# Last feed-forward: weights rounded one stage earlier, the gate's table loaded at the head, x clipped on GpSimd

## What was changed

The maxima, scales and rounding of the last feed-forward's weights move to VectorE's stream in the last group of the third feed-forward, behind its chunks 4, 5, 6 and 9; scales and rounded weights are kept in two tensors made before that stage. In the last feed-forward TensorE transposes all rounded weights ahead of spreading the largest |x|, ScalarE copies them, then runs a Silu on two elements per partition, and only then scales the first group's x. VectorE clips x of the first group alone; GpSimd clips groups 1 to 7, each as soon as it is scaled and its buffer is free.

```diff
--- before.py
+++ after.py
@@ -2585,6 +2585,8 @@
+        wq = sb("wq", [P, ints.CH * P])
+        w3 = [core.w(name).rearrange("p (c d) -> p c d", c=ints.CH) for name in ("l3_g", "l3_u")] + [core.w("l3_d")]
@@ -2794,6 +2797,34 @@
+                def weight_scales():
+                    ch = Chain(dve, ints.scaled, -1, 5)
+                    dve.wait_ge(core.w_loaded[7], 16)
+                    dve.wait_ge(ints.cleared, 1)
+                    for k in range(2):
+                        ch.link(nc.vector.tensor_reduce(ints.wsc[:, 0, 3 * k:3 * k + 3], w3[k], AX.X, ALU.max,
+                                                        apply_absolute_value=True))
+                    ch.link(nc.vector.tensor_reduce(ints.wsc[:, 0, 6:7], w3[2], AX.X, ALU.max, apply_absolute_value=True))
+                    ch.link(nc.vector.tensor_scalar(ints.wsc[:, 1, 0:7], ints.wsc[:, 0, 0:7], 1.0 / ints.QMAX, 1e-30,
+                                                    ALU.mult, ALU.max))
+                    ch.link(nc.vector.reciprocal(ints.wsc[:, 2, 0:7], ints.wsc[:, 1, 0:7]))
+                    ch.done()
+
+                def round_weights(k):
+                    n = ints.I if k == 2 else ints.CH * P
+                    ch = Chain(dve, ints.scaled, 4 + 3 * k, 3)
+                    if k < 2:
+                        for c in range(ints.CH):
+                            ins = nc.vector.tensor_scalar(wq[:, c * P:(c + 1) * P], w3[k][:, c, :],
+                                                          ints.wsc[:, 2, 3 * k + c:3 * k + c + 1], ints.MAGIC,
+                                                          ALU.mult, ALU.add)
+                    else:
+                        ins = nc.vector.tensor_scalar(wq[:, 0:n], w3[2], ints.wsc[:, 2, 6:7], ints.MAGIC, ALU.mult, ALU.add)
+                    ch.link(ins)
+                    ch.link(nc.vector.tensor_scalar(wq[:, 0:n], wq[:, 0:n], ints.MAGIC, ints.QMAX, ALU.subtract, ALU.min))
+                    ch.link(nc.vector.tensor_scalar(ints.wq_bf[:, k, 0:n], wq[:, 0:n], -ints.QMAX - 1.0, None, ALU.max))
+                    ch.done()
@@ -2819,6 +2850,11 @@
+                    if g == GROUPS - 1:
+                        if c == 4:
+                            weight_scales()
+                        if c in (5, 6, 9):
+                            round_weights((5, 6, 9).index(c))
@@ -2828,14 +2864,24 @@
+class Integers:
+
+
     QMAX = 127.0
     MAGIC = 1.5 * 2.0 ** 23
+    I, CH = 352, 3
+
+    def __init__(self, core, ctx):
+        self.wsc = core.sb(ctx, "int_scales", [P, 3, 8])
+        self.wq_bf = core.sb(ctx, "int_weights", [P, 3, self.CH * P], BF16)
+        self.cleared, self.scaled = core.sem("int_weights_cleared"), core.sem("int_weights_scaled")
...
+def l3_ffn(core, nc, out, ints):
+
+
+    CH, QMAX, MAGIC = ints.CH, ints.QMAX, ints.MAGIC
+    wsc, wq_bf = ints.wsc, ints.wq_bf
@@ -2903,7 +2948,14 @@
                 nc.gpsimd.memset(magic[:, 1:2], -MAGIC).then_inc(consts_ready, 1)
-                nc.gpsimd.memset(wq_bf[:, 2, I:CH * P], 0.0).then_inc(consts_ready, 1)
+                for g in range(1, GROUPS):
+                    pool.wait_ge(x_scaled, count(g + 1))
+                    nc.gpsimd.tensor_scalar(xr[:, g % 2, :], xr[:, g % 2, :], MAGIC + QMAX, MAGIC - QMAX - 1.0,
+                                            ALU.min, ALU.max).then_inc(x_clipped, 1)
+                    pool.wait_ge(x_clipped, count(g))
+                    after(pool, gu_done, (g - 1) * CH)
+                    nc.gpsimd.tensor_scalar(xq[:, g % 2, :], xr[:, g % 2, :], MAGIC, None, ALU.subtract)\
+                        .then_inc(xq_ready, 1)
@@ -2912,17 +2964,19 @@
-                pe.wait_ge(consts_ready, count(4))
-                spread_max_tensor(pe, 0)
+                pe.wait_ge(consts_ready, count(3))
                 for k in range(3):
-                    pe.wait_ge(wq_ready, count(k + 1))
                     for c in range(CH):
                         ins = nc.tensor.transpose(wbank[k][:, c * P:(c + 1) * P], wq_bf[:, k, c * P:(c + 1) * P],
                                                   core.ident_bf[:, :])
                     ins.then_inc(wt_done, 1)
+                spread_max_tensor(pe, 0)
                 pe.wait_ge(wT_ready, count(3))
                 for g in range(GROUPS):
-                    pe.wait_ge(xq_ready, count(g + 1))
+                    if g == 0:
+                        pe.wait_ge(x0_ready, count(1))
+                    else:
+                        pe.wait_ge(xq_ready, count(g))
@@ -2949,7 +3003,10 @@
             def _(act):
                 def scale_x(g):
-                    after(act, xq_ready, g - 1)
+                    if g == 2:
+                        act.wait_ge(x0_ready, count(1))
+                    elif g > 2:
+                        act.wait_ge(xq_ready, count(g - 2))
                     nc.scalar.activation(xr[:, g % 2, :], core.xnT[:, cols(g)], ACT.Identity,
                                          bias=magic[:, 0:1], scale=sc[:, RX:RX + 1]).then_inc(x_scaled, 1)
-                act.wait_ge(consts_ready, count(4))
+                act.wait_ge(consts_ready, count(3))
                 nc.scalar.activation(sig[:, :], clips, ACT.Tanh, scale=0.5).then_inc(sig_ready, 1)
-                act.wait_ge(scales_ready, count(1))
-                scale_x(0)
                 for k in range(3):
                     act.wait_ge(wt_done, count(k + 1))
                     nc.scalar.activation(wT[:, k, :], wbank[k][:, 0:CH * P], ACT.Copy).then_inc(wT_ready, 1)
+                nc.scalar.activation(sc[:, 16:18], clips, ACT.Silu).then_inc(gate_loaded, 1)
+                act.wait_ge(scales_ready, count(1))
+                scale_x(0)
@@ -3000,52 +3058,29 @@
-                def clip_x(g):
-                    dve.wait_ge(x_scaled, count(g + 1))
-                    nc.vector.tensor_scalar(xr[:, g % 2, :], xr[:, g % 2, :], MAGIC + QMAX, MAGIC - QMAX - 1.0,
-                                            ALU.min, ALU.max).then_inc(x_clipped, 1)
-                    dve.wait_ge(x_clipped, count(g + 1))
-                    after(dve, gu_done, (g - 1) * CH)
-                    nc.vector.tensor_scalar(xq[:, g % 2, :], xr[:, g % 2, :], MAGIC, None, ALU.subtract)\
-                        .then_inc(xq_ready, 1)
+                def clip_first_x():
+                    dve.wait_ge(x_scaled, count(1))
+                    nc.vector.tensor_scalar(xr[:, 0, :], xr[:, 0, :], MAGIC + QMAX, MAGIC - QMAX - 1.0, ALU.min, ALU.max)\
+                        .then_inc(x0_clipped, 1)
+                    dve.wait_ge(x0_clipped, count(1))
+                    nc.vector.tensor_scalar(xq[:, 0, :], xr[:, 0, :], MAGIC, None, ALU.subtract).then_inc(x0_ready, 1)
 
                 nc.vector.tensor_reduce(mx[:, 0:1], core.x_max[:, :], AX.X, ALU.max)\
                     .then_inc(mx_ready, 1)
-                dve.wait_ge(core.w_loaded[7], 16)
-                ch.link(nc.vector.tensor_reduce(wsc[:, 0, 0:3], wgu[0], AX.X, ALU.max, apply_absolute_value=True))
-                ch.link(nc.vector.tensor_reduce(wsc[:, 0, 3:6], wgu[1], AX.X, ALU.max, apply_absolute_value=True))
                 own_max(0)
-                ch.link(nc.vector.tensor_reduce(wsc[:, 0, 6:7], wd, AX.X, ALU.max, apply_absolute_value=True))
-                ch.link(nc.vector.tensor_scalar(wsc[:, 1, 0:7], wsc[:, 0, 0:7], 1.0 / QMAX, 1e-30, ALU.mult, ALU.max))
-                ch.link(nc.vector.reciprocal(wsc[:, 2, 0:7], wsc[:, 1, 0:7]))
                 dve.wait_ge(sig_ready, count(1))
                 ch.link(nc.vector.tensor_scalar(sig[:, :], sig[:, :], 0.5, 0.5, ALU.mult, ALU.add))
                 spread_max(0)
                 ch.link(nc.vector.tensor_scalar(sc[:, SG:SG + 3], wsc[:, 1, 0:3], sc[:, SX:SX + 1], None, ALU.mult))
                 nc.vector.tensor_scalar(sc[:, SU:SU + 3], wsc[:, 1, 3:6], sc[:, SX:SX + 1], None, ALU.mult)\
                     .then_inc(scales_ready, 1)
-                dve.wait_ge(consts_ready, count(4))
-                for k, n in ((0, CH * P), (1, CH * P), (2, I)):
-                    if k < 2:
-                        for c in range(CH):
-                            ins = nc.vector.tensor_scalar(wq[:, k, c * P:(c + 1) * P], wgu[k][:, c, :],
-                                                          wsc[:, 2, 3 * k + c:3 * k + c + 1], MAGIC, ALU.mult, ALU.add)
-                    else:
-                        ins = nc.vector.tensor_scalar(wq[:, 2, 0:I], wd, wsc[:, 2, 6:7], MAGIC, ALU.mult, ALU.add)
-                    ch.link(ins)
-                    ch.link(nc.vector.tensor_scalar(wq[:, k, 0:n], wq[:, k, 0:n], MAGIC, QMAX, ALU.subtract, ALU.min))
-                    nc.vector.tensor_scalar(wq_bf[:, k, 0:n], wq[:, k, 0:n], -QMAX - 1.0, None, ALU.max)\
-                        .then_inc(wq_ready, 1)
-                    if k == 0:
-                        clip_x(0)
+                clip_first_x()
...
```

(26 more changed lines are left out.)

## The computation

```python
def _L3_ffn_ref(x, clip_x, clip_down, w_gate, w_up, w_down):
    QMAX = 127.0

    def _act_fake_quant(x, clip_factor):
        scale = jax.nn.sigmoid(clip_factor) * jnp.max(jnp.abs(x)) / QMAX
        return jnp.clip(_ste_round(x / scale), -QMAX - 1.0, QMAX) * scale

    def _weight_fake_quant(w):
        scale = jnp.max(jnp.abs(w), axis=1, keepdims=True) / QMAX
        return jnp.clip(_ste_round(w / scale), -QMAX - 1.0, QMAX) * scale
    xq = _act_fake_quant(x, clip_x[0])
    gate = jnp.einsum('bsh,ih->bsi', xq, _weight_fake_quant(w_gate))
    up = jnp.einsum('bsh,ih->bsi', xq, _weight_fake_quant(w_up))
    h = _act_fake_quant(jax.nn.silu(gate) * up, clip_down[0])
    return jnp.einsum('bsi,hi->bsh', h, _weight_fake_quant(w_down))
...
x = x + jnp.tanh(g_ffn[2]) * _L2_ffn_ref(_layernorm(x, axis=-1), ...)
x = x + jnp.tanh(g_xattn[3]) * _L3_xattn_ref(ctx_1024, ctx_1024, _layernorm(x, axis=-1), mask_Bx1xSxS2_ik1, L3_xattn_Wo, L3_xattn_bo)
x = x + jnp.tanh(g_ffn[3]) * _L3_ffn_ref(_layernorm(x, axis=-1), L3_ffn_clip_x, L3_ffn_clip_down, L3_ffn_w_gate, L3_ffn_w_up, L3_ffn_w_down)
```

## The kernel as it stood

| | |
|---|---|
| median of 3 runs | 2257.86 us (2257.61 to 2265.45) |
| the profiled execution: its time, its span | 2260.06 us, 2258.3 us |
| busy over the span | PE 87%, DVE 71%, ACT 37%, POOL 27% |
| third feed-forward, 1959 to 1992 us | PE busy 33.00 us, DVE 20.59, granted clock 1.00 |
| head of the last feed-forward, 2177 to 2190 us | PE busy 5.10 us, DVE 8.27, ACT 5.24, granted clock 0.51 |
| its gate stage, 2190 to 2228 us | PE busy 21.03 us, DVE 37.15, ACT 19.72, POOL 0.00, granted clock 0.54 |
| its down stage, 2228 to 2258 us | PE busy 15.30 us, DVE 22.25, ACT 17.20, POOL 6.83, granted clock 0.73 |
| GpSimd's scaling of a 128x512 float32 tile (down stage, L2910), 8 times | 0.696 us shortest, 0.700 median, 1.333 longest |

### One profiled run, no edit

The page is one execution under the profiler, slowest core; times in us unless marked ns, Lnnn a source line. Parts: engine busy times, 40 slices in busy tenths (PEclk is TensorE's granted clock), DMA queues, the critical chain, the costliest instruction groups (busy, mean ns, idle before and its releaser), DMA issues. The chain is left out here.

```text
span 2258.3 us, 39842 instructions
## 1 busy us (share of the span) xinstructions
PE 1974.6 (87%) x13315; PEld 1117.7 (49%) x13315; DVE 1605.5 (71%) x3311; ACT 827.6 (37%) x1471; POOL 613.5 (27%) x849
## 2 busy tenths in 40 slices
PE   4659999999999879999999989968878999978855
PEld 2634444444444436666666654435553444435531
DVE  4767877877777757777767757757864666657768
ACT  3622112112201116666666653313332222224445
POOL 4541111201210125555455535432210000022201
PEclk8559999999999989999999999989988999999966
DMA  4403203203203231111111110000003442400001
GB/s 109 155 4 76 58 20 75 57 19 75 57 20 74 58 127 36 34 36 33 33 33 33 34 25 0 1 10 13 13 6 92 106 116 59 116 10 16 10 1 37
DMA packets 129710, 106.41 MB, mean 47 GB/s; under 512 B 93352, under 2 KB 111656, under 8 KB 125104
## 3 DMA queue, kind: packets, MB, share of 16 engines
q1 hardware_dynamic: 129584, 104.83, 18.9%
HBM read 80.85 MB, written 2.97 MB: 37 GB/s over the span
## 5 line engine op out<-in xcount | busy, mean ns | idle before, releaser
L1021 PE MATMUL l0f_acc<-l0f_z,w_all 128*128 128x512 f32 x512 | 228.7, 608 | 15.0 <-DVE l0f_z L1229 15.0
L916 POOL TENSOR_TENSOR l0f_v<-l0f_val,l0f_top 64x256 f32<-64x256 f32 x128 | 78.4, 612 | 488.1 <-DVE l0f_val L1191 479.5
L970 PE MATMUL l0f_work<-w_all,l0f_xs 128*128 128x512 f32 x384 | 183.5, 600 | 15.3 <-DVE l0f_val L1186 14.6
L1021 PEld LDWEIGHTS l0f_acc<-l0f_z,w_all 128*128 128x128 f32 x512 | 99.1, 195 | 144.0 <-issue 123.6
L241 POOL TENSOR_SCALAR var_eps<-mean_var 128x4 f32<-128x4 f32 (+1 forms) x64 | 14.6, 229 | 453.9 <-DVE mean_var L225 452.0
L1191 DVE COPY_PREDICATED l0f_val<-l0f_oh,l0f_work 128x512 f32<-128x512 int32 x160 | 116.7, 729 | 23.7 <-PE l0f_work L970 7.5
L2789 DVE TENSOR_TENSOR l2f_hu<-l2f_act_g,l2f_pu 128x512 f32<-128x512 f32 x104 | 71.1, 684 | 68.1 <-ACT l2f_act_g L2715 66.8
L1687 DVE TENSOR_REDUCE l1x_ms_k<-l1x_sq_k 128x8 f32<-128x512 f32 x64 | 43.9, 686 | 103.2 <-ACT l1x_sq_k L1573 103.2
L2715 ACT ACTIVATE l2f_act_g<-l2f_pg 128x512 f32<-128x512 f32 x104 | 61.5, 594 | 149.4 <-PE l2f_pu L2656 137.5
L2664 PE MATMUL l2f_acc<-l2f_hid,w_all 128*128 128x512 f32 x208 | 107.4, 598 | 10.0 <-DVE l2f_hid L2795 10.0
L970 PEld LDWEIGHTS l0f_work<-w_all,l0f_xs 128*128 128x128 f32 x384 | 66.1, 189 | 88.2 <-issue 31.3
(11 more groups left out here) (392 smaller groups left out, 4635.3 us busy)
## 6 DMA issues: line engine op xcount, KB each, us to landing
l0f_first_mask<-onehots SPq DMA_DIRECT2D x32, 512.0 KB, 5.7
w_all<-onehots SPq DMA_DIRECT2D x32, 512.0 KB, 11.8
l1x_v<-l1x_vr SPq DMA_DIRECT2D x256, 64.0 KB, 2.1
w_all<-combination SPq DMA_DIRECT2D x40, 256.0 KB, 5.1
w_all<-in_weights SPq DMA_DIRECT2D x1, 4640.0 KB, 17.0
l0x_m_b<-running_max SPq DMA_DIRECT2D x16, 256.0 KB, 4.5
w_all<-combination SPq DMA_DIRECT2D x16, 224.0 KB, 4.4
w_all<-combination SPq DMA_DIRECT2D x16, 192.0 KB, 4.1
```

Of the source, the lines that this page charges most:

```text
L916: nc.gpsimd.tensor_tensor(v2[a * SEQ:(a + 1) * SEQ, t % 2, b, :, :], val[r, t % 2, :, :].rearrange("p (c a) k -> p c a k", a=2)[:, :, a, : ...
L970: nc.tensor.matmul(value_banks[e % 3][:, :], xs[:, t * P:(t + 1) * P], ve[:, e, :], start=True, stop=True).then_inc(ve_done, 1)
L1021: nc.tensor.matmul(acc[:, :], oe[:, n % E, n // E, :], z[:, n % Z, :], start=(n == 0), stop=(n == C * E - 1)).then_inc(acc_done, 1)
```

## Expected

VectorE was taken to bound the kernel where the change acts; 4.75 us (gate stage) plus 4.25 us (head), at cost 0 in the third feed-forward, gave 9.0 us saved, 0.40%: 2248.9 us, range 2246.0 to 2253.0.

## On the chip

About level: a run takes 0.47% less time than it did.

The changed kernel takes 2248.48 us (median of 6 runs, 2246.95 to 2255.69) beside 2260.64 us for the kernel before (6 runs, 2257.61 to 2265.45). The ratio is 0.9953 with a 95% interval of 0.994 to 0.9965: 10.6 us less, with an interval of 7.9 to 13.6. (The two medians themselves differ by 12.16 us, inside that interval.) The forecast was 2248.9 us.

What follows compares the result with a forecast made beforehand.

Steps and rivals of the forecast that it cites:

- Gate stage: Last feed-forward: both clips of x leave VectorE, a group falls to 4.14 us, seven periods from 33.73 to 28.98: 4.75 us saved.
- GpSimd's pace: Gate stage: GpSimd needs two operations of about 0.70 us a group, inside the 4.14 us period even if they double.
- 18.6 us loss that was feared: Gate stage: GpSimd's fourteen clips, 1.33 us each, hold VectorE up, giving 2267.5 us; chance of slower 0.05.
- Head: Start of last feed-forward: first product 3.6 us behind first scaling, not 8.40; scaling slips to 2182.1 from 2181.55; 4.25 us saved.
- The table load: Head: 1.28 us, counted between first scaling and first product before; afterwards it ends near 2181.7, just hidden.
- Third feed-forward: Its last group: about 6 us of VectorE's work move into 12.4 us of its idle time, TensorE never waits; cost 0.

## Review

### Why the prediction was right

The main cause of the measured 10.6 us (0.47%, interval 7.9 to 13.6) is that VectorE was relieved in two places of the last feed-forward where it sets the pace: 4.68 us in the gate stage (from its first product to the maximum over all groups) and 4.36 us in the head (the part ahead of that product), 9.04 us by the traces. The forecast was 4.75 and 4.25, 9.0 us. Another 1.06 us in the trace go with TensorE's clock at the very end, and were not forecast.

- **Gate stage: 4.75 us forecast, 4.68 measured.** The reading was that VectorE never idles there, so that two clips of about 0.4 us each, taken from it, come off each of seven periods. The seven periods went from 33.73 to 29.05 us together, 0.67 us less each. With the clips put back on VectorE the stage took 37.91 us (37.90 before), and with the clips alone on GpSimd 33.23 (33.22 with the whole change). So this gain hangs on the clips and on nothing else.
- **GpSimd's pace: mis-sized, without effect.** Two operations of 0.70 us were assumed, from a GpSimd operation on the same shape with float32 output. The clip takes 0.615 us, but the one that writes bf16 takes 1.49, so 2.1 us a group instead of 1.4. The forecast held because the margin was checked against twice the assumed cost, 2.8 us, and a group has 4.14. GpSimd did not hold VectorE up: product and reduction still took 1.38 us together, so the 18.6 us loss that was feared did not come. By the Trainium skill, GPSIMD Engine Reference, section Key points, the two engines contend when VectorE runs in a two-port mode or has two inputs in SBUF. This trace agrees as far as it goes: the product reads one input from PSUM, the reduction has one input, and the pair kept its 1.38 us; which mode they ran in no view shows.
- **Head: 4.25 us forecast, 4.36 measured.** Without the rounding between them, the first product follows the first scaling by 3.65 us (3.6 forecast, 8.40 before). The scaling itself slipped, behind nine transposes, from 3.73 to 4.12 us behind the stage's start: 0.39 us, where 0.55 were forecast. The nine transposes took 1.14 us, where 1.50 had been assumed. With the clips put back on VectorE the head still took 7.77 us; with the clips alone on GpSimd and the rounding left in the head it took 12.13 us. So its gain belongs to the early rounding and its new order. The order gives a part away: with the largest |x| transposed ahead of the weights, and no table load ahead, the head took 7.18 us.
- **The table load: off the path in either place.** The forecast counted its 1.28 us into the 8.40 us of the kernel before, and had it just hidden afterwards by starting it ahead of the first scaling. It is hidden, but moving it brings nothing: with the load left where the first gate needs it, the head took 7.77 us, as with the load ahead. It runs while VectorE clips and TensorE multiplies, and ended 0.07 us ahead of the second matmul. In the kernel before it was partly exposed (from 2188.31, where the matmuls ended, to 2189.21, so 0.90 us) because the rounding held the second scaling of x back until then. So 0.90 us of the head's gain are this load, and they come from the early rounding. The Trainium skill, ScalarE: Activation LUTs, section What ACT_TABLE_LOAD costs, gives about 1.28 us for the load and 1.38 us more for a drain. The trace of the kernel without the load ahead shows 1.28 us, from 0.02 us behind the end of the instruction ahead to 0.11 us ahead of the gate, with no room for 1.38 us more; the measurement decides.
- **Third feed-forward: cost 0 forecast, 0 measured.** From VectorE's first product of its last group to the last one it took 32.97 us before and 32.96 changed. TensorE was busy for 33.00 of 33.00 us before and after, while VectorE's busy time rose from 20.59 to 25.95 us: 5.4 us of added work, where about 6 were forecast, fitted into its waits.
- **Down stage: no change forecast, 1.06 us less measured.** This is the term that the sum lacked. At a granted clock of 1.00 the last matmuls and the two sets of transposes take 0.82, 0.60 and 0.66 us, at a granted clock of 0.54, nearly all of it at the lower level of 1.2 GHz, 1.46, 1.06 and 1.06. It does not come with the two parts of the change as such: with the maximum transposed first and no load ahead, everything else as changed, the stage took 26.92 us, as before the change, and with either part alone it took 26.23 and 26.30 us. Whether the changed kernel gets the fast end more often than the one before is open.
- **The time itself.** 2248.9 us forecast, 2248.48 measured. Part of the closeness is luck. The forecast was taken from a median of 2257.86 us of three runs, and the kernel before came out at 2260.64 us over six. That base was 2.78 us too low and the gain between the medians 12.16 us instead of 9.0, and the two nearly cancel. The relative gain was 0.40% forecast and 0.47% measured.

Timed one at a time, the two parts agree with the traces only within wide intervals, and one of them not even so: 6.6 us (3.8 to 9.5) with the clips on VectorE, and 1.8 us (none to 4.1) with the clips alone on GpSimd, make 8.4 us of the 10.6. The last of these lies under the 4.67 us that its own gate stage shows; why is open. The sizes of the parts rest on the traces. What spreads the times was seen in the traces: the last feed-forward starts anywhere from 2176.58 to 2183.52 us in six profiled executions, with the latest and an early one (2177.72) in kernels that are the same up to there. A part of it goes with the granted clock of the third layer's attention, 0.71 in the late one and 0.79 in the early: behind it, at VectorE's first product of the third feed-forward, the late one is 3.79 of its 5.80 us behind.

### What to carry to other kernels

Where one engine runs without a gap through a repeated stage, count its instructions per period: what is taken from it comes off every period, as long as the engine that takes it over needs less than the new period and delivers ahead of need. Work that waits only for weights can go into an earlier stage that another engine paces; look at the idle time of the engine that is to do it, and at how far ahead of need its results are. For gains as small as these, compare the lengths of the stretches between fixed instructions in the traces, and not the spans: here the spans differed by 4.4 us and the stretch by 10.10.

### What was not expected of the hardware

- GpSimd took 1.49 us to subtract a constant from 128x512 float32 values into bf16, and 0.615 us for a minimum and a maximum on the same values into float32. VectorE took 0.43 and 0.42 us for the same two. The 1.49 us also held while VectorE was idle, so contention with VectorE is not its cause. Whether the output type is was not tried.
- TensorE's granted clock at the end differs between kernels with the same work there, from 0.70 to 1.00 over the last 5.75 us, and is worth up to 1.07 us in a down stage of 26.
